# Layer 0: where the band mask of the attention row maxima is added

## The chip, the cores and the metric

The kernel runs on one core of one Trainium2 chip. The metric is the device time of one execution in microseconds, taken as the median of several runs.

## The reference, cut to what matters

The program is two transformer-like layers in fp32. Layer 0 normalizes x (8 batches, 512 tokens, 128 channels), and adds to x a windowed attention and a quantized linear layer of the normalized rows. The attention has 16 heads of 8 channels, and a token sees the tokens at most 128 away:

```
scores = einsum('bhqd,bhkd->bhqk', q, k) * scale
allowed = abs(diff) <= WINDOW            # WINDOW = 128
scores = where(allowed, scores, -1e30)
attn = softmax(scores); ctx = attn @ v; out = ctx @ w_out.T + b_out
```

Layer 1 (another attention, then a mixture of eight experts with two per token) follows; the change doesn't touch it.

## The kernel before, in words

Layer 0 treats the batches one after another, each with 32 **units** (4 groups of 4 heads, called steps, of 8 units each). Query blocks are 128 tokens wide, so a block sees a window of two (first and last block) or three key blocks, 256 or 384 columns. The softmax needs the row maximum of each query row and head before its exponentials, and so the scores are computed twice:

- `piece` (L768 to L785, TensorE): the scores of one query block and one head go into a PSUM bank `A`. A second matmul of the identity with a tile `mask` of 0 and -1e30 adds the band mask on the outer 128 columns of the window (on both sides, 256 columns, for a middle block). There are two banks `A`, used in turn, except in the prologue, where `early` gives six.
- `maxima` (L620 to L627, DVE): one reduction over the bank, negated, gives `mneg`. It frees the bank: `piece` number n+2 waits for the maximum of n (L775).
- `max_parts` (DVE) splits the 16 maxima of a step in two bf16 parts `mp`, `turn_max` (TensorE) transposes them into `misc`, `evac_mT` (ScalarE) copies them to `mT`, and `place_max` (SyncE, L222) writes them by DMA into extra rows of `Qs`.
- `scores` (L794, TensorE) then computes the scores once more, transposed and with the maximum already subtracted through these extra rows, ScalarE takes the exponential, GpSimd zeroes what lies outside the band (L389, L394), and `attend` (L810) multiplies by the values.

A unit holds, in this order on TensorE: `scores` (2 matmuls), two pieces for a step two steps ahead (one of 256 and one of 384 columns, with their masks), some transposes or projections for other batches in most even and some odd units, and `attend` in odd units. On DVE a unit holds two maxima, and in many units a piece of other work: normalization of batch b+2 (units 4 to 15), the context division of batch b-1 (units 5 to 11), `out_x1` (unit 15), `ffn_out` of batch b+2 (units 28 to 31), `max_parts` once a step.

Batch 0 and batch 7 are written out; batches 1 to 6 are a loop of three turns with two batches each. Before batch 0 a prologue computes 24 pieces and maxima. Each engine runs its own list in order; semaphores join them. SyncE's list in a batch begins: wait for `base0` and `xn` of batch b+2, load its x, load `Qs` of batch b+1 (`load_q`, eight DMAs, L201), and then `place_max` for step 1, which unit 8 of TensorE waits for. Before that list SyncE has to store `base2` of the previous turn (L283), which GpSimd adds (L369) after the last `ffn_out` of DVE in unit 31.

Of the kernel before, what the change touches and what calls it, by code (L numbers as in the profile page):

```python
# [19 lines left out]
BF16 = mybir.dt.bfloat16  # L20
I32 = mybir.dt.int32
U32 = mybir.dt.uint32
ALU = mybir.AluOpType
ACT = mybir.ActivationFunctionType
AX = mybir.AxisListType

P = 128
NB = 8
T = 512
NT = T // P  # L30
H = 16
HD = P // H
HG = 4
# [15 lines left out]
def window(t):  # L49

    lo, hi = max(0, t - 1), min(NT, t + 2)
    return lo * P, (hi - lo) * P


def piece_of(k):

    short, j = k % 2 == 0, k // 2
    return ((0, NT - 1) if short else (1, NT - 2))[j // HG], j % HG


def bank_of(step, n, banks):

    return banks[n % 2 if len(banks) == 2 else (2 * UNITS * step + n) % len(banks)]
# [9 lines left out]
def k_slot(h):  # L73

    return h % 2 * (H // 2) + h // 2


def layer0(nc, ctx, x, w_inT, b_in, w_outT, b_out, wqT, wscale, fbias, x1_dram, buf, later):
# [4 lines left out]
    def sb(name, shape, dt=F32):  # L83
        return ctx.enter_context(nc.sbuf_tensor(name, shape, dt))

    def sem(name):
        return ctx.enter_context(nc.semaphore(name))
# [12 lines left out]
    bsum_row = sb("bsum_row", [P, P])  # L100
    ident = buf["ident"]
    ident16 = sb("ident16", [P, P], BF16)
    mask = sb("mask", [P, 2, P], BF16)
    mask_lo, mask_hi = mask[:, 0, :], mask[:, 1, :]
    mhalf = sb("mhalf", [P, NT])

    xb = sb("xb", [P, NT, P])
# [26 lines left out]
    mneg = sb("mneg", [P, 2, NT * HG])  # L134
# [18 lines left out]
    sp_passed, pool_passed, dve_passed = sem("sp_passed"), sem("pool_passed"), sem("dve_passed")  # L153
# [147 lines left out]
    def _(pool):  # L301
        def wait(sem, value):
            pool.wait_ge(sem, value)
            if not isinstance(value, int):
                pool.sem_inc(pool_passed)

        pool.memset(ident[:], 0.0).then_inc(pool_const, 1)
        pool.memset(ident16[:], 0.0).then_inc(pool_const, 1)
        pool.memset(mask_lo, 0.0).then_inc(pool_const, 1)
        pool.memset(mask_hi, 0.0).then_inc(pool_const, 1)  # L310
        pool.memset(mhalf[:], -0.5).then_inc(pool_const, 1)
        wait(pool_const, 5)
        for m in (ident, ident16):
            pool.affine_select(out=m[:], in_=m[:], compare_op=ALU.not_equal, fill=1.0, base=0,
                               pattern=[[-1, P]], channel_multiplier=1).then_inc(pool_const, 1)
# [250 lines left out]
    def _(dve):  # L566
# [22 lines left out]
        def absmax(g):  # L589
            dve.wait_ge(dve_xn, NT * (g + 1))  # L590
            nc.vector.tensor_reduce(amax[:], xn[:], AX.X, ALU.max, apply_absolute_value=True).then_inc(dve_amax, 1)

        def scales(g):
            dve.wait_ge(dve_amax, g + 1)
            if not (isinstance(g, int) and g == 0):
                dve.wait_ge(dve_ffn, NT * g)
            nc.vector.tensor_scalar(xscale[:], amax[:], 1e-6, 1.0 / 127.0, ALU.max, ALU.mult).then_inc(dve_xs, 1)
            dve.wait_ge(dve_xs, g + 1)
            nc.vector.reciprocal(xrec[:], xscale[:]).then_inc(dve_xr, 1)
# [20 lines left out]
        def maxima(step, u, par, banks=A):  # L620

            for n in (2 * u, 2 * u + 1):
                qb, h = piece_of(n)
                dve.wait_ge(pe_A, 16 * step + n + 1)
                nc.vector.tensor_reduce(mneg[:, par, qb * HG + h:qb * HG + h + 1],  # L625
                                        bank_of(step, n, banks)[:, 0:window(qb)[1]], AX.X, ALU.max,
                                        negate=True).then_inc(dve_max, 1)  # L627

        def max_parts(step, par):

# [51 lines left out]
        evac_v(0, 0)  # L682
        absmax(1)
        scales(1)
        for u in range(UNITS):
            maxima(0, u, 0, early)
        max_parts(0, 0)
        for u in range(UNITS // 2):
            maxima(1, u, 1, early)
        ffn_out(1, range(NT))  # L690

        def body(b, p, first, last):
            for u in range(SLOTS):
                hg = u // UNITS
                step = STEPS * b + hg
                if u == 2 and first:
                    max_parts(1, 1)
                for n, v in ahead(u, first):
                    if not (last and hg + n >= STEPS):
                        maxima(step + n, v, (hg + n) % 2)  # L700
                if u % UNITS == 1 and not (first and hg == 0) and not (last and hg == STEPS - 1):
                    max_parts(step + 1, (hg + 1) % 2)
                if u == 3 and not last:
                    evac_v(b + 1, 1 - p)
                if u in (5, 7, 9, 11) and not first:
                    context(b - 1, (u - 5) // 2, misc)
                if u == 15 and not first:
                    out_x1(b - 1)
                if not last:
                    if u in (4, 6):  # L710
                        bn(b + 2, range(u - 4, u - 2))
                    if u == 7:
                        ag(b + 2)
                    if 10 <= u < 14:
                        norm(b + 2, [u - 10])
                    if u == 14:
                        absmax(b + 2)
                    if u == 15:
                        scales(b + 2)
                    if u >= SLOTS - NT:  # L720
                        ffn_out(b + 2, [u - (SLOTS - NT)])
# [9 lines left out]
    def _(pe):  # L731
# [36 lines left out]
        def piece(step, n, hgs, pg, banks=A):  # L768

            qb, h = piece_of(n)  # L770
            h += HG * hgs
            lo, w = window(qb)
            idx = 16 * step + n
            if not (isinstance(step, int) and idx < len(banks)):
                pe.wait_ge(dve_max, idx - len(banks) + 1)  # L775
            out = bank_of(step, n, banks)
            nc.tensor.matmul(out[:, 0:w], Qs[pg][:, h // 2, qb * P:(qb + 1) * P], Ks[pg][:, k_slot(h), lo:lo + w],  # L777
                             start=True, stop=True)

            if 0 < qb < NT - 1:  # L780
                ends, masks = out[:, 0:4 * P].rearrange("p (n w) -> p n w", w=2 * P)[:, :, 0:P], mask[:]
            else:
                ends, masks = (out[:, w - P:w], mask_hi) if qb == 0 else (out[:, 0:P], mask_lo)
            mm = nc.tensor.matmul(ends, ident16[:], masks, start=False, stop=True, skip_group_check=True)  # L784
            mm.then_inc(pe_A, 1)  # L785

        def turn_max(step, par, before):
            pe.wait_ge(dve_mp, 2 * (step + 1))
# [50 lines left out]
                                      start=True, stop=True)  # L839
            mm.then_inc(pe_out, 1)  # L840

        pe.wait_ge(pool_const, 9)
        pe.wait_ge(dma_w, 16 * NCONST)
        pe.wait_ge(dve_const, 1)
        turn_xn(0, (dve_xn, NT))
# [10 lines left out]
        for n in range(2 * UNITS):  # L856
            piece(0, n, 0, 0, early)
        turn_max(0, 0, (dve_v, 1))
        for n in range(UNITS):
            piece(1, n, 1, 0, early)  # L860
            if n == 3:
                turn_xq(1, (act_mT, 1))
        ffn_mm(1, (act_xqT, 2))

        def body(b, p, first, last):
            o = 1 - p
            for u in range(SLOTS):
# [5 lines left out]
                for k, unit in ahead(u, first):  # L873
                    if not (last and hg + k >= STEPS):
                        for n in (2 * unit, 2 * unit + 1):
                            piece(step + k, n, (hg + k) % STEPS, p if hg + k < STEPS else o)
# [858 lines left out]
def build(nc, x, w_inT, b_in, w_outT, b_out, wqT, wscale, fbias, WqT, bq, WkT, bk, WvT, bv, nscale, wrT,  # L1735
          w_up_in, w_dn_in, out):
    x1 = nc.dram_tensor("x1_dram", [NB, T, P], F32).ap()
    xs = nc.dram_tensor("expert_rows", [NE * CAP + P, ROW], F32).ap()
    yk = nc.dram_tensor("results", [TOKENS * TOPK, P], F32).ap()
    with ExitStack() as outer:  # L1740
        def sb(name, shape, dt=F32):
            return outer.enter_context(nc.sbuf_tensor(name, shape, dt))

        buf = layer1_inputs(nc, outer)
        column = {"bqc": bq, "bkc": bk, "nsc": nscale}
        later = [(buf[n], src) for n, src in (("wq", WqT), ("wk", WkT), ("wv", WvT), ("wr", wrT))]
        later += [(buf[n], column[n].rearrange("(p a) -> p a", a=1)) for n in column]
        later += [(buf[n], src.partition_broadcast(P)) for n, src in (("bvr", bv),)]
        with ExitStack() as ctx:
            layer0(nc, ctx, x, w_inT, b_in, w_outT, b_out, wqT, wscale, fbias, x1, buf, later)  # L1750
        x2b = sb("x2b", [P, NB * NT, P])
        tab = sb("tab", [1, 2, NTILES], I32)
        w_up = sb("w_up", [P, NE, 2 * HID])
        w_dn = sb("w_dn", [P, NE * 2, P])
        with ExitStack() as ctx:
            layer1(nc, ctx, x1, buf, xs, x2b, tab, w_up, w_dn, w_up_in, w_dn_in)
        with ExitStack() as ctx:
            experts(nc, ctx, xs, yk, w_up, w_dn, tab, buf["ident"])
        with ExitStack() as ctx:
            combine(nc, ctx, yk, x2b, out)  # L1760
# [35 lines left out]
```

## Time and profile before

| | |
|---|---|
| median of 3 runs | 840.89 us (838.93 to 842.55) |
| profiled execution, first to last instruction (span) | 837.0 us |
| granted TensorE clock, mean | 0.905 |
| busy: TensorE, DVE, ScalarE, GpSimd | 643.9, 509.8, 381.4, 424.6 us |
| maxima on DVE (L625), x496 and 16 more in the prologue | 223.8 us, mean 485 ns |
| mask matmuls (L784), x496 | 125.8 us, mean 254 ns |
| idle of DVE before the maxima | 121.9 us |

The profiled execution's own time is the span of 837.0 us; no other time is listed for it, and the median is 3.9 us above it. A matmul's duration is its latency: matmuls are pipelined, so what one costs TensorE is the distance from its start to the start of the next. Layer 0 takes the span up to about 500 us.

### The profile page before, as it was taken

To read this page: it belongs to the slowest core of one execution; us is meant where nothing else is said; L and a number is where in the kernel's file an instruction comes from. 1 tells how busy PE (TensorE), PEld (TensorE's weight loads), DVE (VectorE), ACT (ScalarE), POOL (GpSimd) and SP (SyncE) were. 2 spreads that over 40 slices of the span, in tenths; PEclk is the share of its full clock that TensorE was granted. 3 is DMA by queue.
4 is the path that set the end of the run, shared out by engine and by line. 5 is a ranking of instruction groups with operands and counts; after the bars stand their busy time and mean duration, and the time that the engine had idled before them with its cause. 6 is when DMAs were issued, how large, how long until landed. Compare 5 with 4: busy or idle time off the path is not lost. (4 is left out here: it accounts for less than half of the span.)

```text
span 837.0 us, 17110 instructions
## 1 busy us (share of the span) xinstructions
PE 643.9 (77%) x4397; PEld 370.2 (44%) x4398; DVE 509.8 (61%) x1469; ACT 381.4 (46%) x837; POOL 424.6 (51%) x523
## 2 busy tenths in 40 slices
PE   2346996997969969789699977787875279999950
PEld 0132443544435435344354534565554236666630
DVE  5657775785748747577677716766656524444425
ACT  2202662753735727447357554454433124444420
POOL 6653562752825626438347333666665315555530
PEclk9999998997979989899989997888989669999975
DMA  1222022021121120221211024111110112222219
GB/s 51 90 75 79 27 71 80 20 96 61 52 77 57 65 81 23 87 70 46 93 44 53 14 64 180 41 52 42 44 44 29 55 35 75 75 74 74 72 29 301
DMA packets 53029, 56.44 MB, mean 67 GB/s; under 512 B 6577, under 2 KB 46901, under 8 KB 51136
## 3 DMA queue, kind: packets, MB, share of 16 engines
q1 hardware_dynamic: 44384, 45.01, 16.9%
q0 software_dynamic: 4352, 8.47, 3.0%
q10 hardware_dynamic: 4224, 2.10, 0.8%
q8 instruction: 37, 0.61, 0.3%
q14 instruction: 32, 0.26, 0.1%
HBM read 32.34 MB, written 23.21 MB: 66 GB/s over the span
## 5 line engine op out<-in xcount | busy, mean ns | idle before, releaser
L625 DVE TENSOR_REDUCE mneg<-A 128x1 f32<-128x256 f32 x496 | 223.8, 485 | 121.9 <-PE A L784 115.7
L511 ACT ACTIVATE Pb<-SB 128x512 f32<-128x512 f32 (+1 forms) x256 | 177.6, 702 | 184.4 <-PE SB L806 183.8
L806 PE MATMUL SB<-Qs,Ks 128*128 128x384 bf16 (+1 forms) x512 | 116.8, 313 | 42.4 <-DMA Qs<-mT 34.4
L777 PE MATMUL A<-Ks,Qs 128*128 128x256 bf16 x496 | 136.0, 313 | 17.3 <-DMA Ks<-parts_dram 8.4
L784 PE MATMUL A<-mask,ident 128*128 128x128 bf16 x496 | 125.8, 254 | 2.5 <-issue 2.5
L389 POOL TENSOR_SCALAR_AFFINE_SELECT Pb<-Pb 128x512 f32<-128x512 f32 x96 | 61.2, 638 | 130.8 <-ACT Pb L511 129.9
L1576 POOL DMA_INDIRECT results<-y,xt x72 | 70.7, 983 | 73.1 <-issue 47.0
L816 PE MATMUL PV<-Pb,Va 128*32 128x256 f32 (+1 forms) x1024 | 98.9, 459 | 1.6 <-POOL Pb L394 1.5
L806 PEld LDWEIGHTS SB<-Qs,Ks 128*128 128x128 bf16 x512 | 37.4, 99 | 128.3 <-issue 93.1
L394 POOL TENSOR_SCALAR_AFFINE_SELECT Pb<-Pb 128x512 f32<-128x512 f32 x96 | 61.6, 642 | 49.8 <-ACT Pb L511 49.1
L1138 POOL DMA_INDIRECT expert_rows<-pay,pos x64 | 63.7, 995 | 35.9 <-DVE pay L1324 18.8
L1680 PE MATMUL UP<-w_up,xT 128*128 x144 | 80.8, 643 | 1.4 <-ACT xT L1589 1.0
L777 PEld LDWEIGHTS A<-Ks,Qs 128*128 128x128 bf16 x496 | 49.8, 100 | 60.4 <-DVE mneg L625 35.9
L1622 DVE COPY hT<-HT 128x256 f32<-128x256 f32 x72 | 30.6, 425 | 65.5 <-PE HT L1651 59.5
L784 PEld LDWEIGHTS A<-mask,ident 128*128 128x128 bf16 x496 | 50.1, 101 | 9.2 <-issue 0.3
L1589 ACT ACTIVATE xT<-XT 128x128 f32<-128x128 f32 x72 | 20.0, 278 | 61.9 <-PE XT L1641 61.9
L1498 PEld LDWEIGHTS l_OU<-l_vs,l_pr 128*128 128x128 f32 x256 | 40.7, 251 | 15.0 <-DVE l_vs L1384 13.8
L1498 PE MATMUL l_OU<-l_vs,l_pr 128*128 128x128 f32 x256 | 40.9, 335 | 6.9 <-DVE l_vs L1384 6.9
L1659 PE MATMUL DN<-w_dn,hT 128*128 x288 | 45.1, 280 | 0.0
L1631 DVE SCALAR_TENSOR_TENSOR h<-sg,xt,UP 128x256 f32<-128x256 f32 x72 | 34.5, 480 | 13.4 <-ACT sg L1610 13.3
L1659 PEld LDWEIGHTS DN<-w_dn,hT 128*128 128x128 f32 x288 | 38.2, 193 | 0.6 <-issue 0.2
L816 PEld LDWEIGHTS PV<-Pb,Va 128*32 128x32 f32 x1024 | 20.6, 109 | 34.0 <-issue 26.7
(205 smaller groups left out, 1055.6 us busy)
## 6 DMA issues: line engine op xcount, KB each, us to landing
xt<-expert_rows SPq DMA_DIRECT2D x72, 65.0 KB
yb<-results SPq DMA_DIRECT2D x8, 512.0 KB, 7.5
parts_dram<-qp SPq DMA_DIRECT2D x9, 384.0 KB, 2.5
parts_dram<-kp SPq DMA_DIRECT2D x9, 384.0 KB, 2.5
Qs<-parts_dram SPq DMA_DIRECT2D x16, 192.0 KB
Ks<-parts_dram SPq DMA_DIRECT2D x16, 192.0 KB
xb<-in_x SPq DMA_DIRECT2D x9, 256.0 KB, 2.8
base_dram<-base SPq DMA_DIRECT2D x9, 256.0 KB, 2.1
```

Of the source, the lines that this page charges most:

```text
L394: pool.affine_select(out=blk, in_=blk, compare_op=ALU.is_ge, fill=0.0, base=0, pattern=[[0, HG], [-1, P]], channel_multiplier=1).then_inc( ...
L511: act.activation(Pb[:, kt, 2 * half:2 * half + 2, 0:w], SB[u % 2][:, :, 0:w], ACT.Exp).then_inc(act_exp, 1)
L625: nc.vector.tensor_reduce(mneg[:, par, qb * HG + h:qb * HG + h + 1], bank_of(step, n, banks)[:, 0:window(qb)[1]], AX.X, ALU.max, negate=Tr ...
L777: nc.tensor.matmul(out[:, 0:w], Qs[pg][:, h // 2, qb * P:(qb + 1) * P], Ks[pg][:, k_slot(h), lo:lo + w], start=True, stop=True)
L784: mm = nc.tensor.matmul(ends, ident16[:], masks, start=False, stop=True, skip_group_check=True)
L806: mm = nc.tensor.matmul(SB[u % 2][:, j, 0:w], Ks[p][:, k_slot(h), kt * P:(kt + 1) * P], Qs[p][:, h // 2, lo:lo + w], start=True, stop=True)
L816: mm = nc.tensor.matmul(PV[32 * c:32 * c + 32, lo:lo + w], Va[p][:, kt, HG * hg + c, :], Pb[:, kt, c, 0:w], start=kt == 0, stop=True, skip ...
L1138: pool.indirect_dma_start(out=xs[:, :], out_offset=bass.IndirectOffsetOnAxis(ap=pos[p][:, i, k:k + 1], axis=0), in_=pay[p][:, k, i, :], in ...
L1498: mm = nc.tensor.matmul(OU[:, i * P:(i + 1) * P], pr[:, kt, i * P:(i + 1) * P], vs[:, kt, :], start=kt == 0, stop=kt == NT - 1)
L1576: pool.indirect_dma_start(out=yk[:, :], out_offset=bass.IndirectOffsetOnAxis(ap=xt[r][:, P + 1:P + 2].bitcast(U32), axis=0), in_=y[r][:], ...
L1659: mm = nc.tensor.matmul(DN[r % 2][:, 0:P], hT[r % 2][:, j * P:(j + 1) * P], w_dn[:, bass.ds(e * 2 + j, 1), :].rearrange("p a d -> p (a d)" ...
L1680: nc.tensor.matmul(UP[r % 2][:], xT[r % 2][:], w_up[:, bass.ds(experts_of[r], 1), :].rearrange("p a d -> p (a d)"), start=True, stop=True) ...
```

## The change

DVE no longer reduces a bank that already holds the mask. It adds a mask tile in SBUF to the scores, multiplies by -1 and takes the minimum, in one instruction with an accumulator output; the masked and negated scores are written back over the bank, where nobody reads them. The mask becomes one fp32 tile of 384 columns, whose middle block is zero; a middle query block uses all of it, the first block its columns 128 to 383, the last block its columns 0 to 255. The mask matmul goes, and the score matmul signals DVE itself. In the loop (step not a constant) a semaphore count is put between the wait and the instruction. DVE waits once for the mask.

```diff
-    mask = sb("mask", [P, 2, P], BF16)
-    mask_lo, mask_hi = mask[:, 0, :], mask[:, 1, :]
+    mask = sb("mask", [P, 3 * P])
+    mask_lo, mask_hi = mask[:, 0:P], mask[:, 2 * P:3 * P]
...
-        pool.memset(mask_lo, 0.0).then_inc(pool_const, 1)
-        pool.memset(mask_hi, 0.0).then_inc(pool_const, 1)
+        pool.memset(mask[:], 0.0).then_inc(pool_const, 1)
         pool.memset(mhalf[:], -0.5).then_inc(pool_const, 1)
-        wait(pool_const, 5)
+        wait(pool_const, 4)
...
                 dve.wait_ge(pe_A, 16 * step + n + 1)
-                nc.vector.tensor_reduce(mneg[:, par, qb * HG + h:qb * HG + h + 1],
-                                        bank_of(step, n, banks)[:, 0:window(qb)[1]], AX.X, ALU.max,
-                                        negate=True).then_inc(dve_max, 1)
+                if not isinstance(step, int):
+                    dve.sem_inc(dve_passed)
+                w, skip = window(qb)[1], P if qb == 0 else 0
+
+                scores_of = bank_of(step, n, banks)[:, 0:w]
+                nc.vector.tensor_tensor_reduce(scores_of, scores_of, mask[:, skip:skip + w], -1.0, 3e38, ALU.add, ALU.min,
+                                               mneg[:, par, qb * HG + h:qb * HG + h + 1]).then_inc(dve_max, 1)
...
+        dve.wait_ge(pool_const, 8)
         for u in range(UNITS):
             maxima(0, u, 0, early)
...
             nc.tensor.matmul(out[:, 0:w], Qs[pg][:, h // 2, qb * P:(qb + 1) * P], Ks[pg][:, k_slot(h), lo:lo + w],
-                             start=True, stop=True)
-
-            if 0 < qb < NT - 1:
-                ends, masks = out[:, 0:4 * P].rearrange("p (n w) -> p n w", w=2 * P)[:, :, 0:P], mask[:]
-            else:
-                ends, masks = (out[:, w - P:w], mask_hi) if qb == 0 else (out[:, 0:P], mask_lo)
-            mm = nc.tensor.matmul(ends, ident16[:], masks, start=False, stop=True, skip_group_check=True)
-            mm.then_inc(pe_A, 1)
+                             start=True, stop=True).then_inc(pe_A, 1)
...
-        pe.wait_ge(pool_const, 9)
+        pe.wait_ge(pool_const, 8)
```

## Rows read from the trace of the kernel before

**Rows 1.** Stretches: us, busy PE, PEld, DVE, ACT, POOL, clock; units 0-7, 8-31.
```profile
118.24:138.93 20.69, 12.34 (x104) 6.26 (x101) 10.40 (x32) 6.37 (x10) 6.81 (x10) 0.91 0.29 92
138.93:174.83 35.90, 35.10 (x289) 18.34 (x289) 28.24 (x70) 24.01 (x39) 22.36 (x29) 0.96 0.13 47
```
**Rows 2.** Timeline, TensorE after long idle: start us, us; in brackets idle before, releaser.
```profile
84.02 0.60 PE L806 MATMUL SB<-Qs,Ks 128*128 128x256 bf16 x2 [3.23 <-DMA Qs<-mT]
...
138.93 0.60 PE L806 MATMUL SB<-Qs,Ks 128*128 128x256 bf16 x2 [7.92 <-DMA Qs<-mT]
...
194.28 0.60 PE L806 MATMUL SB<-Qs,Ks 128*128 128x256 bf16 x2 [6.70 <-DMA Qs<-mT]
```
**Rows 3.** Timeline, the chain from the last `ffn_out` of batch 1 to `load_q`.
```profile
175.24 1.26 POOL L369 TENSOR_TENSOR base<-base,ffn 128x512 f32<-128x512 f32 x1 [1.74 <-DVE ffn L607]
...
178.29 2.27 SPq L208 DMA_DIRECT2D Qs<-parts_dram  x3
```
**Rows 4.** Timeline of TensorE in units 30 and 31 of batch 1.
```profile
172.35 0.27 PE L777 MATMUL A<-Ks,Qs 128*128 128x256 bf16 x1
172.46 0.22 PE L784 MATMUL A<-mask,ident 128*128 128x128 bf16 x1
172.52 0.33 PE L777 MATMUL A<-Ks,Qs 128*128 128x384 bf16 x1
172.68 0.27 PE L784 MATMUL A<-mask,ident 128*128 128x256 bf16 x1
172.79 0.38 PE L806 MATMUL SB<-Qs,Ks 128*128 128x256 bf16 x2
173.20 0.28 PE L777 MATMUL A<-Ks,Qs 128*128 128x256 bf16 x1
...
173.67 0.34 PE L777 MATMUL A<-Ks,Qs 128*128 128x384 bf16 x1
```
**Rows 5.** Timeline of DVE in the same units.
```profile
172.72 0.89 DVE L625 TENSOR_REDUCE mneg<-A 128x1 f32<-128x256 f32 x2 [0.28 <-PE A L784]
173.53 0.34 DVE L607 SCALAR_TENSOR_TENSOR ffn<-misc,xscale,ws_row 128x128 f32<-128x128 f32 x1
173.78 0.92 DVE L625 TENSOR_REDUCE mneg<-A 128x1 f32<-128x256 f32 x2
```
**Rows 6.** Waits of DVE for TensorE, from 143 to 156.4 us: total, times, longest.
```profile
DVE mneg L625 <- PE A L784: 1.1, 3, 0.6
```
**Rows 7.** The same from 156.4 to 164.2 us.
```profile
DVE mneg L625 <- PE A L784: 3.3, 6, 0.7
```
**Rows 8.** The same from 164.2 to 174.9 us.
```profile
DVE mneg L625 <- PE A L784: 1.8, 4, 0.7
```
**Rows 9.** Page, costliest groups: the maxima.
```profile
L625 DVE TENSOR_REDUCE mneg<-A 128x1 f32<-128x256 f32 x496 | 223.8, 485 | 121.9 <-PE A L784 115.7
```
**Rows 10.** Groups of DVE by form: instructions with two tensor inputs, one of them in PSUM.
```profile
L1631 DVE SCALAR_TENSOR_TENSOR h<-sg,xt,UP 128x256 f32<-128x256 f32 x72 | 34.5, 480 | 13.4 <-ACT sg L1610 13.3
...
L607 DVE SCALAR_TENSOR_TENSOR ffn<-misc,xscale,ws_row 128x128 f32<-128x128 f32 x36 | 11.8, 341 | 1.9 <-PE misc L764 1.9
```
**Rows 11.** Timeline of ScalarE in layer 1: an accumulator read and what follows it.
```profile
530.97 0.20 ACT L1221 ACTIVATION_READ_ACCUMULATOR l_pr<-l_S,l_mneg 128x1 f32 x1
531.06 0.68 ACT L1221 ACTIVATE l_pr<-l_S,l_mneg 128x512 f32<-128x512 f32 x1
```
**Rows 12.** Timeline of DVE in layer 1: a two-instruction operation.
```profile
527.60 0.07 DVE L1281 MATCH_VALUE_LOAD ix<-mx,sc 128x8 f32 x1
527.65 0.16 DVE L1281 FIND_INDEX8 ix<-mx,sc 128x8 uint32<-128x8 f32 x1
```
**Rows 13.** Timeline of DVE, `ag` in the loop: wait, semaphore count, instruction, four times.
```profile
252.63 0.84 DVE L577 BATCH_NORM_AGGREGATE mv<-stats 128x2 f32<-128x6 f32 x4
```
**Rows 14.** Group of `ag`, one instruction.
```profile
L577 DVE BATCH_NORM_AGGREGATE mv<-stats 128x2 f32<-128x6 f32 x36 | 5.5, 172 | 0.7
```
**Rows 15.** Timeline of TensorE in the prologue, after the first sixteen maxima.
```profile
60.28 0.20 PEld L791 LDWEIGHTS misc<-ident,mp 128*8 128x8 bf16 x4 [2.54 <-DVE mp L638]
```

## The prediction

> **What bounds the kernel now.** I read the busy time by stretches first, since layer 0 repeats one pattern per batch. Batch 1 falls into two parts [rows 1]. Units 8 to 31 take 35.9 us and TensorE is busy 35.10 of them, DVE 28.24. Units 0 to 7 take 20.69 us with TensorE busy 12.34. The timeline says why: unit 8 waits 7.92 us for the DMA that places the maxima in `Qs` [rows 2], and that DMA stands in the queues behind `load_q`. The chain of that DMA starts at the end of the batch before: last `ffn_out` on DVE, GpSimd at 175.24, `load_q` at 178.29 [rows 3], and unit 8 of the next batch starts at 194.28 [rows 2], 16.0 us after `load_q`. The reader is to see that units 0 to 7 are timed by transfers, which the change leaves alone, and units 8 to 31 by the compute engines. The same row, with a wait between these two sizes, stands ahead of unit 8 in four batches (1, 2, 4, 6); batches 3 and 5 follow a turn of the loop, where TensorE loses time and so reaches unit 8 late by itself. Batch 0 waits 3.23 us [rows 2].
>
> Within units 8 to 31 I then asked DVE's waits for TensorE. From 143 to 156.4 us (units 10 to 19: normalization, context, `out_x1`) DVE waits only 1.1 us in 13.4 [rows 6]: both engines are full. From 156.4 to 164.2 (units 20 to 23 and the start of 24) it waits 3.3 us in 7.8 [rows 7]: TensorE sets the time. From 164.2 to 174.9 it waits 1.8 us [rows 8], and TensorE waits for DVE too: the two hold each other through the two banks.
>
> **What the change removes.** In a unit at full clock the mask of the 256 column piece takes TensorE 0.06 us (172.46 to 172.52) and that of the 384 column piece 0.11 us (172.68 to 172.79) [rows 4]: 0.17 us of a unit, and 24 x 0.17 = 4.1 us of units 8 to 31. The weight loads beside them lie under the matmuls. In units 0 to 7 the saving only lengthens the wait for the DMA.
>
> **What it adds.** Let d be what one maximum takes DVE more. Today two maxima, 640 columns, take 0.81 us from start to next start (172.72 to 173.53) [rows 5], although they last 485 ns each [rows 9]: neighbours overlap by some 0.08 us. The trace has no add-and-minimum, so d is bounded.
> - The pass over the columns: two tensor inputs with one in PSUM go at 139 ns per 128 columns (480 less 341) [rows 10], one column per step as the reduction. For 256 columns 480 ns stand against the reduction's shorter mean. The next instruction starts 0.25 us after such a 128 column one [rows 5]. So the pass costs 0 to 0.06 us more; I take 0.03. A write to PSUM by DVE is in no row, and I count it within this.
> - The accumulator: the nearest row is ScalarE's accumulator read, an instruction of its own, with the next start 0.09 us later [rows 11]. DVE's own short first half of a two-part operation takes 0.05 [rows 12]. If the result came out with the main pass, as in today's reduction, 0. I take 0.09.
> - The count between wait and instruction: `ag` in the loop has the same pattern and 4 of them take 0.84 us [rows 13] at 0.172 each [rows 14], so 0.22 from start to start, 0.05 after the end of the one before. If the maxima lost their overlap in this way, 0.13 more. But a maximum, at 0.485 us [rows 9], lasts over twice these 0.22, so that waiting and counting for the next can run beside it. I take 0 where DVE is full, and 0.05 us once where DVE waits for TensorE.
>
> So d = 0.12, with ends 0 and 0.06 + 0.09 + 0.13, some 0.25 (0.28 if all fall together).
>
> The Trainium skill ("VectorE: DVE Perf Modes", Two Vector instructions with no wait between them) says that an operation on the Vector engine which also writes out its accumulator is two instructions. No row here shows one on DVE; if it holds, the end d = 0 goes.
>
> **The sum for one batch, units 8 to 31.**
> - Units 8 and 9, at the low one of the clock's two levels after the wait (two score matmuls last 0.60 us at 138.93 [rows 2], 0.38 at 172.79 [rows 4]): the masks cost TensorE up to double, some 0.6 us; it gains that less DVE's 4 x 0.12: -0.3 with the part of DVE's that is covered.
> - Units 10 to 19, both full: DVE's 20 maxima add 20 x 0.12 = 2.4; of the 1.1 us of idle about half can be used up. +1.8.
> - Units 20 to 25, TensorE sets: 6 x 0.17 = -1.0; DVE's additional 12 x 0.12 = 1.4 fits in the 3.3 us of idle.
> - Units 26 to 31, and the two maxima runs before: take the pair 30/31. The first piece starts at 172.35, the piece that needs its bank at 173.20, the next at 173.67 [rows 4]. The first distance loses the mask's 0.06 and gains 0.12 + 0.05; the second gains 0.12; after the last piece its mask's 0.11 goes: +0.12 a pair, +0.4 for three pairs. The full stretch at 164.2 to 169 adds about +0.2. Together +0.6.
> Sum +1.1 us a batch. `ffn_out` of unit 31 comes behind these maxima, so it goes straight into the chain of rows 3 and into the start of the next loads.
>
> **The sum for the kernel.** Six such batches (1 to 6): +6.6. Prologue: TensorE waits 2.54 us for DVE's maxima [rows 15], 24 of them run nearly without a gap, and `ffn_out(1)`, which stands behind them, starts the loads: 24 x 0.12 = +2.9. Batch 0: its units 0 to 7 have doubled maxima, 3.23 us of wait cover them; after that less other work on DVE than later: +0.5. Batch 7: only units 0 to 15 have pieces, and no loads, hence no wait to hide in: +0.8. Layer 1 is untouched. Loop turns: DVE's list gets longer, TensorE's shorter; both lie under the transfer wait, 0. Together +10.8, say +11 us: 837.0 to 848 for the profiled execution, and with the median 3.9 above it, 852 us.
>
> **Rivals.**
> 1. DVE's surplus is small: d of 0.05 or less. Then units 10 to 19 give +0.3, 20 to 25 -1.0, 26 to 31 -0.1, 8 and 9 -0.4: -1.2 a batch, -7 for six, prologue +1.2, the rest -0.5: 835 us. With d = 0 it is -0.5, -1.0, -0.7, -0.4, that is -2.6 a batch, and 825 us. For it: TensorE is busy 35.1 of 35.9 us and this is the engine that is relieved. Against: DVE is as full in ten of the 24 units, and d has three parts that are each positive or nil. It decides at d = 0.08.
> 2. It cancels, d from 0.06 to 0.09: 837 to 845 us.
> 3. The semaphore count breaks the overlap of DVE's instructions in the loop: d = 0.25. Units 10 to 19: +4.3; 20 to 25: 12 x 0.25 = 3.0, just the idle, -0.3; 26 to 31: +2.6; 8 and 9: +0.2. +6.8 a batch, +41, prologue +3 (no count there), batches 0 and 7 +4: 889 us. For it `ag` [rows 13]; against, that a long instruction hides list work.
> 4. The pass runs at half rate. The Trainium skill ("Vector Engine (DVE) Microarchitecture Reference", Points that are easy to get wrong) says that a two-tensor operation of this family with two sources in SBUF that are not bf16 takes twice the time. As a mechanism here: the pass takes another 1.09 ns a column, 0.35 us a maximum on average, d = 0.47; DVE's 28.24 us of units 8 to 31 plus 48 x 0.47 is 51 where 35.9 stood, +15 a batch, and with prologue and ends some 950 us. But one source is in PSUM, and such an instruction goes at full rate [rows 10].
>
> **Chances.** Forecast (d 0.09 to 0.17, 845 to 866 us) 0.44; rival 1 0.22; rival 2 0.16; rival 3, with all d above 0.17, 0.16; rival 4 0.02. A time within 0.5% (836.7 to 845.1) is about what a measurement of this kernel can tell from none. Faster 0.22, same 0.17, slower 0.61. Eight times in ten: from 831, which takes in most of rival 1, to 885, nearly all of rival 3.
>
> **What would show it.** Right: two DVE records per maximum, the second a short accumulator read; distance of two maxima plus next start near 1.05 us instead of 0.81; DVE without idle from unit 10 to 19 and TensorE waiting for `mneg` there; idle of DVE for TensorE halved in 20 to 25; the wait ahead of unit 8 longer than 7.9 us by about the mask time of eight units (1.4 us); `load_q` to unit 8 still 16 us. Wrong: one record of the reduction's length (rival 1), starts of maxima further apart than their durations (rival 3), a pass of over 0.7 us for 256 columns (rival 4), or unit 8 no longer waiting for the DMA, for then units 0 to 7 would count as well.

## The result, and the profile after

| | before | after |
|---|---|---|
| time, median | 841.7 us | 851.1 us (847.6 to 855.1) |
| ratio | 1 | 1.010, 95% interval 1.0071 to 1.0129 |
| span of the profiled execution | 837.0 us | 845.8 us |
| busy TensorE / DVE | 643.9 / 509.8 us | 619.2 / 533.8 us |

The median before is now that of four runs. The change costs about 9 us. TensorE has 25 us less to do, DVE 24 us more. First the page of the kernel after, its costliest groups (busy, mean ns of one, idle before and its releaser), to be read beside [rows 9]; the last line is the weight load's row in the kernel before:

```profile
L629 DVE CUSTOM_DVE_ANT_0 A<-A,mask 128x256 f32<-128x256 f32 x496 | 238.4, 509 | 105.6 <-PE A L781 92.8
...
L781 PEld LDWEIGHTS A<-Ks,Qs 128*128 128x128 bf16 x496 | 49.4, 100 | 118.4 <-DVE mneg L629 95.0
...
L629 DVE DVE_READ_ACCUMULATOR2_ANT mneg<- 128x1 f32 x512 | 72.2, 141 | 0.0
```
```profile
L777 PEld LDWEIGHTS A<-Ks,Qs 128*128 128x128 bf16 x496 | 49.8, 100 | 60.4 <-DVE mneg L625 35.9
```

The maximum is now two records, the pass (485 ns became 509) and an accumulator read of 141 ns. TensorE's weight load of a score matmul, which waits for the bank, stands idle 95.0 us for DVE's maxima, against 35.9 before. Where that happens, by stretches of batch 1 (the columns of [rows 1]; units 0 to 7, then 8 to 31):

```profile
117.00:137.61 20.61, 10.84 (x85) 5.21 (x83) 11.10 (x48) 6.14 (x10) 6.79 (x10) 0.85 0.28 92
137.61:174.90 37.29, 33.65 (x242) 14.96 (x243) 30.47 (x118) 23.69 (x39) 22.24 (x29) 0.94 0.13 45
```

Units 0 to 7 take what they took: the transfer still sets them. Units 8 to 31 take 1.4 us longer although TensorE's busy time fell by 1.45 us: it is idle 3.6 us, where it was idle 0.8 [rows 1]. DVE is idle 6.8 us, where it was idle 7.7, so it isn't full either. A stage that grows while neither engine is full points to the way from one to the other and back; the experiments test this. TensorE's clock doesn't explain the loss: from 84 to 480 us its mean granted share is 0.93 in both kernels. The waits of TensorE's weight loads for DVE from 84 to 480 us (us in total, times, longest) show the same, before and after:

```profile
PEld A L777 <- DVE mneg L625: 28.9, 89, 1.2
```
```profile
PEld A L781 <- DVE mneg L629: 84.5, 202, 2.8
```

And those of DVE for TensorE, which got fewer, from 107.3 us in 138 waits, but did not vanish:

```profile
DVE A L629 <- PE A L781: 84.5, 105, 8.1
```

The timeline of units 30 and 31, to be laid beside [rows 4, 5]:

```profile
172.18 0.49 PE L781 MATMUL A<-Ks,Qs 128*128 128x256 bf16 x2
...
172.65 0.43 DVE L629 CUSTOM_DVE_ANT_0 A<-A,mask 128x256 f32<-128x256 f32 x1 [0.17 <-PE A L781]
173.00 0.14 DVE L629 DVE_READ_ACCUMULATOR2_ANT mneg<- 128x1 f32 x1
173.00 0.60 DVE L629 CUSTOM_DVE_ANT_0 A<-A,mask 128x384 f32<-128x384 f32 x1
173.19 0.28 PE L781 MATMUL A<-Ks,Qs 128*128 128x256 bf16 x1 [0.31 <-DVE mneg L629]
...
173.51 0.34 DVE L606 SCALAR_TENSOR_TENSOR ffn<-misc,xscale,ws_row 128x128 f32<-128x128 f32 x1
173.71 0.34 PE L781 MATMUL A<-Ks,Qs 128*128 128x384 bf16 x1 [0.23 <-DVE mneg L629]
```

Read three distances in it.
- Room on DVE: from the first pass to the next it is 0.35 us, from there to `ffn_out` 0.51, together 0.86; before it was 0.81 [rows 5]. The read starts together with the next instruction and hardly takes room of its own. A maximum costs DVE some 0.03 us more here.
- Start: from the score matmul to DVE's pass 0.47 us (172.18 to 172.65). Before it was 0.37 with a mask matmul of 0.06 in between [rows 4, 5]. Something else added 0.16.
- Release: from the pass's start to the score matmul that needs its bank 0.54 (172.65 to 173.19) and 0.71 (173.00 to 173.71) us; before 0.48 (172.72 to 173.20) and about 0.61 (173.06, which is 172.72 and the 0.34 between two reductions, to 173.67) [rows 4, 5].

So the DVE instruction is nearly as cheap to hold as the reduction, but it starts late and lets go late.

The trace's records show where the late start comes from. In the kernel before, the record of the reduction itself carries the wait. In the kernel after, the wait and the count are a record of their own (EVENT_SEMAPHORE, 0.02 us) at 172.50, 0.32 us after the score matmul, and the pass starts 0.15 us behind it; the signal that frees the bank stands in the accumulator read. Batches 0 and 7, written out and without the count, are a check within the same run: there the pass most often starts 0.311 us after the score matmul, in batches 1 to 6 0.463 us.

### The profile page after: what moved, and what is told of

Its sections match the earlier page's. It is cut to its first block and busy times, and to the rows that moved or that the text cites. A ratio compares the mean times of both kernels' runs of the same rounds, so it can differ in the third digit from the quotient of the medians.

```text
span 845.8 us, 16982 instructions
## 1 busy us (share of the span) xinstructions
PE 619.2 (73%) x3885; PEld 337.3 (40%) x3886; DVE 533.8 (63%) x1981; ACT 376.6 (45%) x837; POOL 422.7 (50%) x522
## 5 line engine op out<-in xcount | busy, mean ns | idle before, releaser
L629 DVE CUSTOM_DVE_ANT_0 A<-A,mask 128x256 f32<-128x256 f32 x496 | 238.4, 509 | 105.6 <-PE A L781 92.8
L510 ACT ACTIVATE Pb<-SB 128x512 f32<-128x512 f32 (+1 forms) x256 | 175.5, 702 | 192.5 <-PE SB L803 191.8
L813 PE MATMUL PV<-Pb,Va 128*32 128x256 f32 (+1 forms) x1024 | 98.9, 459 | 1.6 <-POOL Pb L393 1.5
L629 DVE DVE_READ_ACCUMULATOR2_ANT mneg<- 128x1 f32 x512 | 72.2, 141 | 0.0
L1628 DVE SCALAR_TENSOR_TENSOR h<-sg,xt,UP 128x256 f32<-128x256 f32 x72 | 34.6, 480 | 13.4 <-ACT sg L1607 13.3
L1370 DVE TENSOR_REDUCE l_mneg<-l_S 128x1 f32<-128x512 f32 x32 | 20.7, 685 | 21.3 <-remote 19.0
L1638 PE MATMUL XT<-l_ident,xt 128*128 128x128 f32 x72 | 20.1, 279 | 16.2 <-DMA xt<-expert_rows 16.2
```

The source lines that it names most:

```text
L510: act.activation(Pb[:, kt, 2 * half:2 * half + 2, 0:w], SB[u % 2][:, :, 0:w], ACT.Exp).then_inc(act_exp, 1)
L629: nc.vector.tensor_tensor_reduce(scores_of, scores_of, mask[:, skip:skip + w], -1.0, 3e38, ALU.add, ALU.min, mneg[:, par, qb * HG + h:qb * ...
L813: mm = nc.tensor.matmul(PV[32 * c:32 * c + 32, lo:lo + w], Va[p][:, kt, HG * hg + c, :], Pb[:, kt, c, 0:w], start=kt == 0, stop=True, skip ...
```

## The experiments

Two theories. **Handshake** (also "round trip", theory 1): the loss is in the later start (the wait and the count are instructions of their own) and the later release (behind the accumulator read). **Room** (theory 2): the loss is DVE time, as the forecast had it. Each ratio is to the kernel before, run on the same chip. Three chips were used, with medians of the kernel before of 836.7 us (e1 to e4), 841.3 (e5 to e8) and 841.2 (e9 to e12), so ratios are to be compared; where runs are subtracted below, it is the difference of their ratios times 841.7 us. The last three columns are distances in us, taken from the first pieces of the units of batches 1 to 6: *start*, from the score matmul to the maximum (most frequent value, the case in which DVE waits); *release*, from the maximum to the next score matmul in the same bank (5th percentile, so where TensorE really waits for it); *to next*, from one maximum to the one behind it (most frequent value).

| kernel | mask matmul | DVE | ratio (95%) | start | release | to next |
|---|---|---|---|---|---|---|
| before | yes | reduction | 1 | 0.366 | 0.481 | 0.341 |
| e1 | no | reduction | 0.983 (0.9795 to 0.9863) | 0.310 | 0.481 | 0.341 |
| e2 | yes | count, reduction | 1.002 (1.0001 to 1.0039) | 0.477 | 0.482 | 0.342 |
| e3 | no | count, reduction | 0.992 (0.989 to 0.9952) | 0.422 | 0.481 | 0.342 |
| e5 | no | e3 and a memset | 0.996 (0.9946 to 0.9983) | 0.422 | 0.481 | 0.350 |
| e6 | no | e5, the memset releases | 0.996 (0.9942 to 0.9982) | 0.422 | 0.489 | 0.350 |
| e9 | no | e3 and a copy | 1.004 (1.0019 to 1.0064) | 0.421 | 0.482 | 0.402 |
| e10 | no | e9, the copy releases | 1.009 (1.0057 to 1.0121) | 0.421 | 0.541 | 0.402 |
| after | no | count, add-and-minimum | 1.010 (1.0071 to 1.0129) | 0.463 | 0.547 | 0.350 |
| e4 | yes | count, add-and-minimum | 1.020 (1.0159 to 1.0241) | 0.518 | 0.548 | 0.350 |

**e1, TensorE's half alone.** The kernel before without its mask matmuls. The maxima run over the whole window.

```diff
-            mm = nc.tensor.matmul(ends, ident16[:], masks, start=False, stop=True, skip_group_check=True)
-            mm.then_inc(pe_A, 1)
+                             start=True, stop=True).then_inc(pe_A, 1)
```

> The kernel before without its mask matmuls: TensorE's half of the change alone; DVE reduces as before. Leaves out the band mask of the maxima (each is taken over the whole window). Both theories expect a gain of 2 to 3 us in units 8 to 31 of a batch where TensorE sets the time or the two wait for each other, nothing in units 0 to 7: 820 to 828 us, ratio 0.975 to 0.985. If TensorE's 0.17 us of a unit counted everywhere, 512 maxima give 43 us: 798 us.

823.5 us against 836.7. The masks are worth 14.4 us (1.7% of 841), as expected.

**e2, the count alone**, in the kernel before.

```diff
                 dve.wait_ge(pe_A, 16 * step + n + 1)
+                if not isinstance(step, int):
+                    dve.sem_inc(dve_passed)
                 nc.vector.tensor_reduce(
```

> The kernel before with the semaphore count put between the wait and the reduction of each maximum in the loop, and nothing else. Theory 1 (round trip): in the trace of the changed kernel DVE starts 0.47 us after the start of the 256 column piece it waited for, in the one before 0.37 with the mask matmul in between; the separate wait delays a start by 0.10 to 0.16 us, in the loop only, where DVE waits for TensorE: +5 to +10 us. Theory 2 (room on DVE, as predicted: 0.05 us where DVE waits, else nothing): at most +2 us.

838.3 us, +0.2%, that is 1.7 us. This is what the room theory expected; the +5 to +10 us of the handshake theory did not come. But the start moved by 0.111 us. The delay is there and this kernel hides it, in all likelihood because TensorE, with its masks, is the slower of the two; e3 tests that.

**e3, both of these.**

> Both edits of the two kernels before this one: no mask matmul, and the count, with the plain reduction. Leaves out the band mask of the maxima. The changed kernel less this one is the price of the add-and-minimum instruction alone. Theory 1: e1 plus 6 to 12 us, about 833 us, since without the mask matmuls TensorE waits for the bank more often. Theory 2: e1 plus at most 2 us, and the instruction carries all the rest, some 25 us.

830.9 us. With the masks gone the same count costs 0.9%, 7.7 us (the runs of e1 and e3, at 819.8 to 824.4 and 829.6 to 832.5 us, don't overlap), as the handshake theory expected here; the room theory had at most 2. Read it in two timelines, e1 first, then e3; the score matmul of a first piece, its maximum, and the score matmul that gets its bank:

```profile
170.56 0.43 PE L777 MATMUL A<-Ks,Qs 128*128 128x256 bf16 x2
170.87 1.23 DVE L625 TENSOR_REDUCE mneg<-A 128x1 f32<-128x256 f32 x3 [0.33 <-PE A L777]
...
171.35 0.28 PE L777 MATMUL A<-Ks,Qs 128*128 128x256 bf16 x1
```
```profile
169.66 0.43 PE L779 MATMUL A<-Ks,Qs 128*128 128x256 bf16 x2
170.08 0.89 DVE L627 TENSOR_REDUCE mneg<-A 128x1 f32<-128x256 f32 x2 [0.27 <-PE A L779]
...
170.56 0.28 PE L779 MATMUL A<-Ks,Qs 128*128 128x256 bf16 x1 [0.25 <-DVE mneg L627]
```

0.31 us to the reduction in e1, 0.42 in e3, and 0.48 back in both. The Trainium skill ("Perfetto Trace Analysis", DVE / Act Engine Instruction) has an instruction decoded and pushed into a wait queue before its semaphores are satisfied. That fits: in e1 the record of the reduction itself carries the wait, in e3 a record of its own holds wait and count, 0.315 us after the score matmul in the median, and the reduction starts 0.107 us behind it. The trace shows the delay, not the queue.

**e4, DVE's half alone**: the kernel after with the mask matmul kept as well (the mask is then added twice).

> The changed kernel with the mask matmuls put back beside the mask on DVE (the mask is added twice): DVE's half alone, TensorE not relieved. If the two halves add, before plus 27 us, 868 us (ratio 1.03), with e1 at 824. If the change's cost is that of a fuller DVE, its idle for TensorE goes on shrinking to nothing; if it is the round trip, TensorE's waits for the maxima and DVE's waits for TensorE are both there.

854.1 us, 1.020. DVE's half costs 2.0% with the masks on TensorE, and 2.7% without them (after against e1), so the two halves of the change don't add. The waits in both directions are there, as the handshake theory had it. What differs with the masks is the count alone: 1.7 us with them (e2), 7.7 without. The add-and-minimum costs 15 us either way (e4 less e2, and after less e3), so this kernel does not hide its cost.

**e5 and e6, a short instruction behind each reduction.** In e5 a one-column memset that nobody waits for, in e6 the memset signals the bank's release.

```diff
                 nc.vector.tensor_reduce(..., negate=True).then_inc(dve_max, 1)
+                nc.vector.memset(junk[:, par, n:n + 1], 0.0)
```

> Kernel e3 (no mask matmul, count, plain reduction) with a memset of one column behind each maximum that signals nothing: DVE's spacing grows by about 0.06 us a maximum (a one-column memset lasts 0.06 us in the trace of before), the release of the bank does not move. Leaves out the band mask of the maxima. If room on DVE sets the price (the prediction's model, d = 0.06: 20 maxima of the full stretch, 16 of the end, the prologue), e3 plus 10 us, about 841. If the round trip sets it, the memset only delays the second maximum of a unit: e3 plus 3 to 5 us.

> Kernel e5 with the bank released by that memset instead of by the reduction: same spacing, the release 0.06 to 0.1 us later. Leaves out the band mask of the maxima. Round trip: e5 plus 4 to 8 us, since TensorE waits for the release in most units of e3. Room on DVE: equal to e5 within 1 us.

838.2 and 838.5 us, on a chip where the kernel before takes 841.3. Neither decides. e5 is 3.6 us above e3 (give or take 3), which is in the range of the handshake theory, but the memset moved DVE's spacing by only 0.009 us at the first piece and 0.014 at the second, not by the 0.06 on which the room theory's 10 us rested. e6 tells nothing on the release: the memset, 59 ns, ends with the reduction, so the release came only 0.008 us later.

**e7 and e8, hiding the way.** Half of `attend` is put between the two score matmuls that wait, in the kernel after (e7) and before (e8), so that TensorE has work while DVE answers.

```diff
+                if whose:
+                    attend(*whose, heads=range(0, 2))
...
+                if whose:
+                    attend(*whose, heads=range(2, HG))
```

> The changed kernel with attend of the odd units cut in two: two heads between scores and the first piece, two between the pieces, so that TensorE has 0.3 to 0.4 us of own work in each round trip it waits for now. Round trip: TensorE's waits for the maxima shrink, 0.5 us in a pair of units, some 3 to 4 us a batch at best and half of it where DVE is full: 830 to 840 us, below the kernel before. Room on DVE: no more than 3 us from the changed kernel, about 845.

> The same cut of attend in the kernel before, to see what it is worth by itself. There TensorE waits for the maxima some 29 us from 84 to 480 us, against 118 in the changed kernel, so it can give less: round trip says 0.99 of before, 828 to 834 us, and that the changed kernel with the cut (e7) comes near it or below. Room on DVE: no change, 836.

929.6 and 934.0 us: both far slower, where 830 to 840 and 828 to 834 us were expected, a miss that has nothing to do with maxima: the busy time of `attend`'s matmuls rose from 98.9 to 188.6 us in e7 and to 187.3 in e8. e7's timeline shows why; its two halves of one `attend`:

```profile
159.78 0.63 PE L813 MATMUL PV<-Pb,Va 128*32 128x256 f32 x4
...
160.55 0.62 PE L813 MATMUL PV<-Pb,Va 128*32 128x256 f32 x4
```

Two heads, four matmuls, take as long as all four heads did (eight matmuls of this form in 0.64 us). The heads lie in different column strips of the array and run side by side; cut in two, they are paid for twice. The pair can't decide between the theories.

**e9 and e10, a copy in place of the memset**: one column from SBUF to SBUF, 142 ns like the accumulator read. In e10 it signals the release.

```diff
-                                        negate=True).then_inc(dve_max, 1)
-                nc.vector.tensor_copy(junk[:, par, n:n + 1], mhalf[:, 0:1])
+                                        negate=True)
+                nc.vector.tensor_copy(junk[:, par, n:n + 1], mhalf[:, 0:1]).then_inc(dve_max, 1)
```

> The kernel with the count and without the mask matmuls (run e3), plus a copy of one column from SBUF to SBUF on DVE behind every maximum, which nobody waits for: a stand-in for the accumulator read (141 ns) that follows each add-and-minimum. It leaves out the band mask of the maxima, as e3 does. The reduction itself still releases the bank. Theory 1 (the time lost is in the handshake: a later start after the wait and the count, and a later release behind the accumulator read; room on DVE is not short): a few us above e3's ratio of 0.992, so 0.993 to 1.002. Theory 2 (room on DVE is what costs): the copy takes 50 to 60 ns of DVE per maximum if it doesn't overlap the next pass, 20 x 0.055 = 1.1 us a batch in the full units, so +7 to +10 us: 1.001 to 1.005.

> As e9, but the one-column copy, not the reduction, signals that the bank of scores has been read, as the accumulator read does in the kernel after. The only difference from e9 is when TensorE is released. The same part of the mask is left out. Theory 1: the release comes some 0.06 to 0.14 us later, and TensorE waits for it at most pieces of units 20 to 31: 12 units x 2 pieces x 0.06 to 0.1 us, partly covered by its queue, so +4 to +8 us over e9. Theory 2: DVE has the same work, so the time of e9 within 1.5 us. If the copy ends within 0.02 us of the reduction's own end in the trace, the pair can't tell them apart.

844.8 and 848.8 us. This time the release moved, by 0.06 us, at unchanged room; e10's timeline, the same three events as above:

```profile
174.57 0.44 PE L781 MATMUL A<-Ks,Qs 128*128 128x256 bf16 x2
...
174.99 0.42 DVE L628 TENSOR_REDUCE mneg<-A 128x1 f32<-128x256 f32 x1 [0.33 <-PE A L781]
...
175.53 0.28 PE L781 MATMUL A<-Ks,Qs 128*128 128x256 bf16 x1 [0.31 <-DVE junk L631]
```

It costs 4 us, the low end of what the handshake theory gave and not the nothing of the other (the two kernels' intervals overlap at their ends, so the size is rough, 4 give or take 3). But e9 gives room its due as well: its ratio lies just above what the handshake theory gave and in the range of the other. 0.061 us of DVE per maximum cost 10 us. Room is not free; the change takes about half of that.

**e11 and e12, one piece of each unit.** Add-and-minimum for the 384 column piece only (e11) or the 256 column piece only (e12); the other keeps mask matmul and reduction.

```diff
+                if not (n % 2):          # e12: if not (n % 2 == 0)
                     nc.vector.tensor_reduce(...).then_inc(dve_max, 1)
+                    continue
```

> The band mask of the maxima by add-and-minimum (with wait and count) for the second, 384 column, piece of a unit only, where the mask matmul costs TensorE 0.11 us; the first piece keeps its mask matmul (0.06 us) and the plain reduction with the wait in the instruction. Theory 1 (the handshake costs, 0.1 to 0.16 us at each start after the count when DVE is the one that waits): DVE mostly waits at the first piece, and that keeps its fused wait; so two thirds of TensorE's gain (0.9 of 1.35 us a batch) against a quarter to a half of the loss: 0 to -0.6 us a batch, ratio 0.993 to 1.002, below both kernels at best. Theory 2 (the instruction's own length and count cost alike everywhere): half of the net loss of 1.6 us a batch less the larger share of the gain, +0.5 us a batch: 1.004 to 1.007.

> The reverse of e11: add-and-minimum with wait and count for the first, 256 column, piece only; the 384 column piece keeps its mask matmul and the plain reduction. Theory 1: the first piece's start delay is kept in full while only 0.06 us per unit of TensorE's work goes: slower than before, ratio 1.006 to 1.013, some 5 to 10 us above e11. Theory 2: within 3 us of e11.

840.9 us, ratio 0.999 (0.997 to 1.0011), and 847.7 us, 1.0064 (1.0043 to 1.0086): 6 us apart. That lies in what the handshake theory gave and outside the 3 us of the other, yet the pair does not decide: e11 frees TensorE of the mask that costs 0.11 us and e12 only of the one of 0.06, and if e1's 14.4 us split in this proportion, the masks alone put the two 4.2 us apart (an estimate). What is left, 2 us, is within the error of 2.5. The waits of DVE in the loop show where it mostly waits, at the first piece; e11, then e12:

```profile
DVE mneg L634 <- PE A L798: 87.8, 104, 8.4
DVE A L639 <- PE A L791: 7.2, 24, 0.5
```
```profile
DVE A L639 <- PE A L791: 109.4, 129, 8.0
```

In most units a count at the second piece is taken up while DVE is still busy with the first; at the first piece DVE is idle and waiting, and the count's whole delay lies on the way. That this makes it cheap at the second piece fits e11, which draws level with the kernel before, but isn't shown apart from the masks.

**Putting the sum together.** The masks give 14.4 us (e1) and the count takes 7.7 back (e3 less e1). The instruction takes 15.1 more (after less e3, give or take 3.6). Priced by the other runs: room, 0.03 of the 0.061 us that cost 10.1 us in e9 (e9 less e3), 5.0 us; release, 0.066 us at the first piece and 0.10 at the second where e10's 0.06 cost 4.0 us, 5.6; a start 0.04 us later than e3's, at 7.7 us for 0.112, 2.8. That is 13.4 of the 15.1, within the error. These three prices are estimates in proportion, each from a difference that is itself uncertain by a third or more, and no run has the add-and-minimum in the loop without the count. What is shown is that the start, the release and the room each cost time; the split of the 15.1 us is not.

**The version that beats both** is e1: no band mask in the maxima at all, 0.983. It is sound in exact arithmetic, since any number not below the masked maximum may be subtracted ahead of the exponential and `Pb` is masked on GpSimd afterwards; it would lose digits only if scores outside the band stood far above those inside.

## Why the prediction was right, and where it was not

The time, 852 us, and the sign came out: 851.1 measured. The largest term did not, and costs that the forecast had left out made up for it. With the d that was measured, the forecast's own sum gives rival 1's 835 us, so that the number came out as well as it did is luck; what was right is that the transfers set units 0 to 7 and that the change loses more on DVE's side than the masks are worth.

1. *Units 0 to 7 are timed by transfers.* Right: unit 8 waits 7.88, 7.32, 4.97, 6.90, 6.09 and 7.29 us for the DMA in batches 1 to 6. From `load_q` to unit 8 it is 16.2 to 16.8 us, before 16.0 to 17.1. That this wait would grow by 1.4 us in batch 1 was wrong: TensorE saves 1.5 us of work there (12.34 to 10.84) and waits 1.9 us for DVE instead.
2. *What the masks are worth.* Right. The case d = 0 stood at 825 us, 16 below 841; e1, which is that case, measured 14.4 below.
3. *d = 0.12 per maximum.* Too large by two and a half to four times. Where DVE has waited for the first piece, two maxima take 0.865 us to the next instruction against 0.806, 0.03 each; where they follow each other without a pause, as in the prologue, 0.897 against 0.796, 0.05 each. The pass was well sized (0.03 forecast; it lasts 0.01 longer at 256 columns, 0.04 at 384). The accumulator read, put at 0.09 by ScalarE's, holds the instruction that starts with it only 0.03 us longer if that is another add-and-minimum, and 0.005 if it is `ffn_out` (0.258 us to its successor before, 0.263 after). It is an instruction of its own, 141 ns. The Trainium skill ("VectorE: DVE Perf Modes", Two Vector instructions with no wait between them) states that; the trace agrees.
4. *The count: nothing where DVE is full, 0.05 once where it waits.* The place was right (in e3 the second of two maxima starts no later, 0.342 us behind the first), the size not: 0.112 us at a start, and 0.04 more when the add-and-minimum follows the count. `ag` [rows 13] measured a back-to-back rate, and what was needed was the latency after a wait.
5. *The release.* Not in the forecast as a term of its own: 0.07 to 0.11 us per bank, because the signal comes with the read. The pair 30/31 was forecast at +0.12 us and measured +0.10 (2.70 to 2.80 us from the start of this pair of units to the start of the next), from different parts.
6. *The sum by place.* Prologue +2.9 forecast, +0.6 measured (`load_q` of batch 0); from the first to the last of the 24 maxima DVE takes 1.0 us more. Batches 1 to 6 +1.1 each forecast; the five distances from `load_q` to `load_q` that begin in batch 1 are +1.6 each (56.3 to 57.9 us on average), and the rest of layer 0 behind them is +0.1. Batch 0 +0.5 forecast, -1.9 measured (54.2 to 52.3 us). It has no count, so its maxima don't start late, and the masks alone are worth 2.8 us there (e1, 51.3 us). A single distance is uncertain by about a microsecond, though: e3, whose batch 0 is that of e1, took 52.6. Layer 0 together +6.9 in the profiled executions; the 1.9 us left are in layer 1, which has no edit.
7. *Full DVE in units 10 to 19.* Wrong: DVE waited 1.4 us there, before 1.1 [rows 6]. TensorE waiting for `mneg` was right (2.5 us, 8 times). In 20 to 23 DVE's idle time went from 3.3 [rows 7] to 2.0 us, roughly the halving.

Rival 1 had d right (0.05 or less) and the outcome wrong, for it counted room only; rival 2, with d from 0.06 to 0.09, had neither. Rivals 3 and 4 are out: passes start 0.35 us apart while lasting 0.43, and one of 256 columns takes 0.431 us.

## What to carry to other kernels

Where two engines hand two banks back and forth, ask of an edit not only how long the engine is busy but when it starts after the signal and when it signals: here 0.11 us of delay at the start cost 7.7 us over the maxima of the loop, and nearly nothing (1.7 us) while the partner still had its masks. A wait that stands in the instruction starts it 0.11 to 0.15 us earlier here than one with a count in a record of its own, and this shows only in a place where the engine waits. Relieving one engine of 25 us is worth what the next bound lets through: 14 with everything else unchanged, less than nothing with a slower answer.

## What the hardware showed unasked

- An accumulator read on DVE (141 ns) starts at the same time as the next pass. When another add-and-minimum stands directly ahead, a pass of 256 columns holds its successor back for 0.383 us in place of 0.350. A plain one-column copy as long as the read holds the next start back by 0.061 us, a memset (59 ns) by 0.009 to 0.014.
- An add-and-minimum with one source and its output in PSUM takes 0.133 us more from start to start for another 128 columns, the reduction 0.134 (both in the prologue, without a pause). The records last 431 ns for 256 columns and 586 for 384, against 422 and 549.
- Matmuls into different 32 column strips of the array run side by side: 4 of them take 0.63 us and 8 take 0.64. The Trainium skill ("TensorE: Matmul & The Clock Gate", Part 3: Packing small matmuls) has small matmuls at several tile positions run concurrently; the trace agrees.
